# A graph layer over a dense 8192 x 8192 adjacency: loads in chunks of four pieces instead of two, and one projection for all groups

### What is the reference?

```
h = maximum(layernorm(x, eps=1e-5), 0)                  # x: 8192 x 64
deg = sum(adj, axis=1)                                  # adj: 8192 x 8192, zeros and ones, float32
nb_agg = adj @ h / maximum(deg, 1)
out = x + relu(concatenate([h, nb_agg], axis=1) @ W.T)  # W: 64 x 128
```

### What was edited?

A chunk is now four pieces (4 MB) and the ring has four slots. In a whole group a chunk takes every second piece of a run of eight, so that one partition receives 32 KB that lie together in memory, and the 64 feature tiles come in the order which the parts need as well: the second projection and its buffers are gone. For that the prologue copies the transposed h to SBUF a second time in permuted order (`hp_out`, on ScalarE), and projects from there. The parts are aggregated over 512 columns, with even tiles on the upper and odd tiles on the lower 64 partitions of `agg`, and a product with `pair` joins the two (`join`). TensorE aggregates the pieces of the first chunk between the projections of the prologue. The pieces reduced directly are again four in a whole group (chunk 4), four in the first part instead of two, and two in the second, at another place; the last two pieces arrive in halves and quarters. The diff follows in its core.

```diff
-    S = 2
+    S = 4
     SLOTS = RING // S
     CHUNK = S * PIECE
     NP = adj.shape[0] * RING // (NG - 1)
     NCH = NP // S
     TP = NT // NP
     TL = NT // RING
-    LEAD = 4
-    DIRECT = (8, 9)
+    LEAD = 2
+    DIRECT = 4
+    PART_DIRECT = 2
...
     def by_group(a):
-        a = a.rearrange("(g r) (j s) p c -> g (r j) (s p c)", r=NP // RING, s=S)
-        return a.rearrange("g j (q e) -> g j q e", q=P)
+        a = a.rearrange("(g r) (j a v) p c -> g (r j) v a (p c)", r=NP // RING, a=S, v=TL // TP)
+        return a.rearrange("g j v a (b e) -> g j v a b e", b=Q4)
 
     chunks = by_group(adj)
     chunks_ahead = by_group(adj[NP // RING:])
-    last_chunks = adj_parts.rearrange("r (j s) p c -> r j (s p c)", s=S).rearrange("r j (q e) -> r j q e", q=P)
+    last_chunks = adj_parts.rearrange("r (j a) p c -> r j (a p c)", a=S).rearrange("r j (q e) -> r j q e", q=P)
+
+    def chunk(of, g, k):
+        return of[g, k // 2, k % 2]
...
-        KEPT = 5 * C
         ring = sb("ring", [P, RING * PIECE])
         acc = sb("acc", [P, PIECE])
         lead = sb("lead", [P, PIECE])
         proj = sb("proj", [P, NT * D])
-        proj_more = sb("proj_more", [P, NT * D - KEPT])
         h_t = sb("h_t", [P, NT * D])
         x_t = sb("x_t", [P, NT * D])
         agg_sb = sb("agg_sb", [P, C])
         tmp_sb = sb("tmp_sb", [P, C])
         quarters_sb = sb("quarters_sb", [P, C])
-        pick = sb("pick", [P, P])
+        pick = sb("pick", [P, P + D])
+        pair = sb("pair", [P, D])
+        hp_more = sb("hp_more", [P, C])
...
-        def proj_last(tile):
-            at = tile * D
-            return x_t[:, at:at + D] if at < KEPT else proj_more[:, at - KEPT:at - KEPT + D]
...
-        p2_banks = [h_tr, p_mm]
         root = x_tr[0]
 
         quarters = x_tr[1]
         Q = P // 4
+
+
+
+        joined = h_tr[0]
+
+        hp = [[agg_sb, tmp_sb], [quarters_sb, hp_more]]
...
+        HALF, QUARTER = PIECE // 2, PIECE // 4
+        TAIL = ([(2 * i * PIECE, 2 * PIECE) for i in range(4)] + [(i * PIECE, PIECE) for i in range(8, RING - 2)]
+                + [((RING - 2) * PIECE + i * HALF, HALF) for i in range(3)]
+                + [((RING - 1) * PIECE + i * QUARTER, QUARTER) for i in range(2, 4)])
         tail_landed = [sem(f"tail_landed{i}") for i in range(len(TAIL))]
 
-        PART_DIRECT = (11, 12)
-        TAIL_DIRECT = (7, 8)
-
-        CLOSED = RING - 4
+
+        TAIL_DIRECT = (6, 7)
+        CLOSED = 8
         WHOLE = LAST * NP
-        FOLDED = WHOLE + RING + CLOSED + 7
+        FOLDS = 2 * (RING - CLOSED) - 2
+        FOLDED = WHOLE + RING + CLOSED + FOLDS + 1
...
             for k in range(SLOTS):
-                sp.dma_start(slot(k), chunks[0, k]).then_inc(slot_landed[k], 16)
+                sp.dma_start(slot(k), chunk(chunks, 0, k)).then_inc(slot_landed[k], 16)
...
                     ahead = k + SLOTS
-                    reload(g, k, chunks[g, ahead] if ahead < NCH else chunks_ahead[g, ahead - NCH])
+                    reload(g, k, chunk(chunks, g, ahead) if ahead < NCH else chunk(chunks_ahead, g, ahead - NCH))
             for k in range(NCH):
                 ahead = k + SLOTS
-                reload(LAST - 1, k, chunks[LAST - 1, ahead] if ahead < NCH else last_chunks[0, ahead - NCH])
+                reload(LAST - 1, k, chunk(chunks, LAST - 1, ahead) if ahead < NCH else last_chunks[0, ahead - NCH])
```

ScalarE and VectorE:

```diff
+            def hp_out(c):
+
+                if c >= 2:
+                    act.wait_ge(projected, (c - 1) * BPC)
+                for b in range(BPC):
+                    act.wait_ge(h_transposed, c * BPC + b + 1)
+                    for v in range(2):
+                        src = h_tr[b][:, :].rearrange("f (a v b s) -> f v a b s", a=2, v=2, s=S)[:, v]
+                        dst = hp[c % 2][v][:, :].rearrange("f (s a b) -> f a b s", s=S, a=S)[:, 2 * b:2 * b + 2]
+                        nc.scalar.copy(dst, src).then_inc(hp_ready, 1)
+
             def h_out(c):
                 copy_out(c, h_transposed, h_tr, h_t, h_t_ready)
 
@@ -245,48 +275,46 @@
             square(2)
             x_out(2)
             root_of_var(1)
+            hp_out(0)
             h_out(0)
             p_out(0)
             x_out(3)
             square(3)
             root_of_var(2)
+            hp_out(1)
             h_out(1)
             p_out(1)
             root_of_var(3)
+            hp_out(2)
             h_out(2)
             p_out(2)
+            hp_out(3)
             h_out(3)
             p_out(3)
...
-            def copy_aggregate(used, n, width):
+            def copy_aggregate(used):
                 act.wait_ge(pieces_used, used)
-                nc.scalar.copy(agg_sb[:, 0:width], agg[:, 0:width]).then_inc(agg_read, 1)
-
-            def copy_quarters(n, width):
+                nc.scalar.copy(agg_sb[:, :], agg[:, :]).then_inc(agg_read, 1)
+
+            def copy_quarters(n):
                 act.wait_ge(acc_read, n + 2)
-                nc.scalar.copy(quarters_sb[:, 0:width], quarters[:, 0:width]).then_inc(quarters_read, 1)
+                nc.scalar.copy(quarters_sb[:, :], quarters[:, :]).then_inc(quarters_read, 1)
 
             with act.Fori(0, LAST - 1) as g:
-                copy_aggregate(g * NP + NP, g, C)
-                copy_quarters(g, C)
+                copy_aggregate(g * NP + NP)
+                copy_quarters(g)
                 act.wait_ge(finished, g + 2)
                 act.dma_start(out[g], x_t[:, bass.ts(g, C)]).then_inc(out_stored, 16)
-            act.wait_ge(out_stored, 16 * (LAST - 1))
-            for f in range(CH * BPC):
-                act.wait_ge(projected_last, f + 1)
-                at = f * C
-                dst = x_t[:, at:at + C] if at < KEPT else proj_more[:, at - KEPT:at - KEPT + C]
-                nc.scalar.copy(dst, p2_banks[f // 2 % 2][f % 2][:, :]).then_inc(proj_last_ready, 1)
-            copy_aggregate(WHOLE, LAST - 1, C)
-            copy_quarters(LAST - 1, C)
+            copy_aggregate(WHOLE)
+            copy_quarters(LAST - 1)
             act.wait_ge(finished, LAST + 1)
             act.dma_start(out[LAST - 1], x_t[:, (LAST - 1) * C:LAST * C]).then_inc(out_stored, 16)
-            copy_aggregate(WHOLE + RING, LAST, PC)
-            copy_quarters(LAST, PC)
+            copy_aggregate(WHOLE + RING)
+            copy_quarters(LAST)
             act.wait_ge(finished, LAST + 2)
             act.dma_start(out[LAST][:, 0:PC], x_t[:, LAST * C:LAST * C + PC]).then_inc(out_stored, 16)
-            copy_quarters(LAST + 1, PC)
-            copy_aggregate(WHOLE + 2 * RING, LAST + 1, PC)
+            copy_quarters(LAST + 1)
+            copy_aggregate(WHOLE + 2 * RING)
             act.wait_ge(finished, LAST + 3)
             act.dma_start(out[LAST][:, PC:C], x_t[:, LAST * C + PC:NG * C]).then_inc(out_stored, 16)
...
-            def rest_of_group(g, before):
-                for k in range(LEAD, NCH):
-                    if k in DIRECT:
+            def rest_of_group(g, before, first=LEAD, end=NCH, direct=DIRECT):
+                for k in range(first, end):
+                    if k == direct:
                         continue
                     dve.wait_ge(slot_landed[k % SLOTS], landed(g, k))
-                    if k == LEAD:
+                    if k == first:
                         dve.wait_ge(acc_read, g + 1)
-                    accumulate(acc, lead if k == LEAD else acc, of_slot(k), before + k * S,
-                               past=S * len(DIRECT) if k + 1 == DIRECT[0] else 0)
-
-            def finish(n, width, columns):
+                    accumulate(acc, lead if k == first else acc, of_slot(k), before + k * S,
+                               past=S if k + 1 == direct else 0)
+
...
-                nc.vector.tensor_tensor(tmp, agg_sb[:, 0:width], tmp, ALU.mult).then_inc(finish_chain, 1)
+                dve.wait_ge(*ready)
+                nc.vector.tensor_tensor(tmp, aggregated[:, 0:width], tmp, ALU.mult).then_inc(finish_chain, 1)
...
-            open_group(LAST, WHOLE)
-            finish(LAST - 1, C, slice((LAST - 1) * C, LAST * C))
-            done, so_far = WHOLE + LEAD * S, lead
-            for m in range(LEAD, SLOTS):
-                dve.wait_ge(slot_landed[m], landed(LAST, m))
-                if m == LEAD:
-                    dve.wait_ge(acc_read, LAST + 1)
-                for j in of_slot(m):
-                    if j in PART_DIRECT:
-                        continue
-                    past = len(PART_DIRECT) if j + 1 == PART_DIRECT[0] else 0
-                    accumulate(acc, so_far, [j], done, past)
-                    done, so_far = done + 1 + past, acc
-
-
+            open_group(LAST, WHOLE, 1)
+            finish(LAST - 1, slice((LAST - 1) * C, LAST * C), agg_sb, (agg_read, LAST))
+            rest_of_group(LAST, WHOLE, first=1, end=SLOTS, direct=PART_DIRECT)
+
+
+            done = WHOLE + RING
             dve.wait_ge(tail_landed[0], 16)
             accumulate(lead, piece(0), [1], done)
```

(305 more changed lines are left out.)

20 lines of the change are left out of this document (11 added, 9 removed).

### Where does the old version spend its time?

One profiled execution on the slowest core, in us unless ns is written; L12 is line 12 of the kernel. 1 busy time (PEld: TensorE's weight loads), 2 busy tenths in 40 slices (PEclk: granted clock), 3 DMA queues, 4 the chain that ended last, 5 costly groups with the idle time before them and its releaser, 6 DMA issues.

```text
span 652.3 us, 7345 instructions
## 1 busy us (share of the span) xinstructions
PE 545.4 (84%) x2984; PEld 199.8 (31%) x2984; DVE 564.2 (86%) x307; ACT 34.5 (5%) x60; POOL 1.8 (0%) x14
## 2 busy tenths in 40 slices
PE   3799999797886978879698797878879789988896
PEld 3643332222221222222222222222222226444553
DVE  6899998969899698996989969898898969889797
ACT  5510000000000000000000000000000002000000
POOL 1000000000000000000000000000000000000000
PEclk9899999999999999999999999999999999999999
DMA  8999999999999999999999999999999999999993
GB/s 349 429 426 425 427 431 423 432 431 423 432 431 423 432 431 423 431 432 423 431 431 424 431 431 424 430 426 431 429 431 424 427 431 425 428 428 426 427 417 129
DMA packets 21503, 272.92 MB, mean 418 GB/s; under 512 B 2672, under 2 KB 2928, under 8 KB 4720
## 3 DMA queue, kind: packets, MB, share of 16 engines
q1 hardware_dynamic: 19872, 270.54, 97.7%
q10 hardware_dynamic: 1616, 2.16, 0.9%
HBM read 270.60 MB, written 2.10 MB: 418 GB/s over the span
## 4 chain that ended last, share of the span: by engine, by line
DMA 69%; PE 26%; DVE 3%; ACT 1%; issue 1%; SPq 0%; DVEq 0%
DMA ring<-adj 58%; PE agg L516 20%; DMA ring<-adj_parts 10%; PE x_tr L526 3%; PE p_mm L478 1%; DVE lead L357 1%; DMA proj<-x 1%; DVE proj L315 1%; PE p_mm L490 1%; PE h_tr L490 1%; DVE var L322 1%; DVE proj L333 0%; DVE neg_mean L312 0%; PE x_tr L464 0%; DVE tmp_sb L384 0%
## 5 line engine op out<-in xcount | busy, mean ns | idle before, releaser
L516 PE MATMUL agg<-ring,proj 128*64 128x512 f32 x1792 | 403.9, 597 | 69.8 <-DMA ring<-adj 68.3
L357 DVE TENSOR_TENSOR acc<-acc,ring 128x2048 f32<-128x2048 f32 x143 | 327.8, 2292 | 46.0 <-DMA ring<-adj 39.5
L516 PEld LDWEIGHTS agg<-ring,proj 128*64 128x64 f32 x1792 | 122.7, 137 | 348.0 <-issue 219.4
L357 DVE TENSOR_TENSOR lead<-lead,ring 128x2048 f32<-128x2048 f32 x50 | 114.6, 2292 | 25.1 <-DMA ring<-adj 18.3
L516 PE MATMUL agg<-ring,x_t 128*64 128x256 f32 x320 | 36.7, 382 | 3.9 <-DMA ring<-adj_parts 3.1
L526 PE MATMUL x_tr<-ring,ones 128*32 128x512 f32 (+1 forms) x288 | 31.2, 551 | 9.0 <-DMA ring<-adj 7.7
L263 ACT COPY agg_sb<-agg 128x512 f32<-128x512 f32 (+1 forms) x9 | 4.8, 539 | 475.4 <-PE agg L516 475.4
L516 PEld LDWEIGHTS agg<-ring,x_t 128*64 128x64 f32 x320 | 23.0, 137 | 18.6 <-DMA ring<-adj_parts 4.0
L384 DVE RECIPROCAL tmp_sb<-tmp_sb 128x512 f32<-128x512 f32 (+1 forms) x9 | 27.0, 2998 | 0.3
L516 PE MATMUL agg<-ring,proj_more 128*64 128x256 f32 x192 | 22.7, 383 | 3.6 <-DMA ring<-adj_parts 3.6
L357 DVE TENSOR_TENSOR lead<-ring 128x2048 f32<-128x2048 f32 x9 | 20.6, 2290 | 1.8 <-DMA ring<-adj 1.3
(11 more groups left out here) (61 smaller groups left out, 119.9 us busy)
## 6 DMA issues: line engine op xcount, KB each, us to landing
ring<-adj SPq DMA_DIRECT2D x112, 2048.0 KB, 33.4
ring<-adj_parts SPq DMA_DIRECT2D x12, 2048.0 KB, 33.4
ring<-adj_parts SPq DMA_DIRECT2D x7, 1024.0 KB, 32.4
proj<-x SPq DMA_DIRECT2D x4, 512.0 KB, 5.7
out<-x_t ACTq DMA_DIRECT2D x7, 256.0 KB, 9.6
ring<-adj_parts SPq DMA_DIRECT2D x1, 512.0 KB, 31.1
ring<-adj_parts SPq DMA_DIRECT2D x2, 256.0 KB, 27.5
out<-x_t ACTq DMA_DIRECT2D x2, 128.0 KB, 4.3
```

The source lines that it names most:

```text
L357: nc.vector.tensor_tensor(to[:, :], so_far[:, :], piece(j), ALU.add).then_inc(pieces_added, grown)
L516: last = nc.tensor.matmul(agg[half * D:(half + 1) * D, 0:width], weights(first + t), at[:, t, half, :], start=(first + t == 0), stop=(firs ...
```

### How long did it take before?

| | |
|---|---|
| time, median of 3 runs | 654.17 us (654.12 to 654.22) |
| the profiled execution: time / span | 654.14 us / 652.3 us |
| TensorE busy (matmul) | 545.4 us (84%) |
| VectorE busy | 564.2 us (86%) |
| ScalarE busy | 34.5 us (5%) |
| mean granted clock of TensorE | 0.993 |
| HBM read, mean rate over the span | 270.60 MB, 418 GB/s |
| loads of 2048 KB / 1024 KB, issue to landing | 33.4 us / 32.4 us (median) |

### Did it help?

The kernel took 2397.8 us (median of 6 runs) against 654.19 us: a ratio of 3.66, with an interval of 3.65 to 3.68. One of the six runs took 3171.1 us, at a granted clock of 1.00; it is in the median and not in the ratio, and what made it longer is not known. The span of the profiled execution is 2397.2 us, its mean granted TensorE clock 0.633.

What follows compares the result with a forecast made beforehand. The prediction took the kernel to be bound by its loads, 16 fully busy DMA engines at 429 GB/s. It summed 654.2 - 6 (longer rows) + 1 (starved queue) = 649 and predicted 649.5 us, range 645 to 656.

Steps and rivals of the forecast that it cites:

- a chunk of 4 MB was to land in about 9.7 us: Ring of four slots: VectorE adds a chunk in 4 x 2.29 us against about 9.7 us for its landing.
- strongest way to slower: Whole groups: 4 MB slots return late, queue dry about a microsecond in each of eight groups, 661 us; slower had 0.15.
- Longer rows: Adjacency loads: 32 KB rows save a further 0.02 to 0.03 us per MB, 5 to 7 us over 256 MB.
- a cost per row: Loads: 2.62, 2.50 and 2.44 us per MB at 4, 8 and 16 KB rows looked like a fixed cost per row.
- The first reload: Prologue: needed near 46 us, with both engines' starts delayed by up to 6 us; 0 to 2 us lost.
- The sixteen copies on ScalarE: Prologue: sixteen more copies at some 0.4 us delay VectorE's first sum and TensorE's first aggregation by up to 6 us.
- The end: Last sums run back to back on VectorE from 638.46 us, TensorE's last aggregation hardly behind; nothing taken off.
- The joining product: End of the kernel: the product hides behind the 1.75 us reciprocal.
- the chain of last sums on VectorE: End of the kernel: the back-to-back sums from 638.46 us form a chain that stays the same length.
- The removed second projection: It lies where the loads already ran at full rate, so removing it brings nothing.

### Why was the prediction wrong?

**Main cause.** The forecast was 649.5 us; the kernel took 2397.8 us, because each load of a whole group ran on 4 of the 16 DMA engines. The change describes the source of a chunk as 4 slabs of 32 rows, and a load was dealt out over as many engines as that outermost dimension allowed. With only the two dimensions swapped (32 x 4 rows, the same rows from the same addresses) the kernel took 656.6 us. With 8 slabs it took 1523.5 us at a DMA share of 0.50. With an outermost dimension of 4 put on the kernel before, where it had been 128, that kernel took 2344.1 us. The closing packets (one for each engine that works on a load) count 16, 16, 8 and 4 engines for outermost dimensions of 32, 128, 8 and 4. The Trainium skill, "DMA: Bandwidth & Descriptors", section "Why a DMA increments its semaphore by 16 and not by 1", states the rule: the engines used are the largest number up to 16 that divides the slowest dimension, other than 1, of both source and destination. The runs agree: for a destination of 128 partitions it gives 4, 8 and 16 engines for 4, 8 and 32.

**The step that failed: a chunk of 4 MB was to land in about 9.7 us.** The prediction took the rate of the kernel before, 429 GB/s on 16 engines, and changed only the length of a row. It read the diff's source view for the 32 KB rows and not for the dimension outside them. Four engines moved 109 GB/s, so a chunk took 4.19 MB / 109 GB/s = 38.5 us. The 235 MB of the whole groups take 2155 us at that rate instead of 548, 1607 us more. The rest of the 1744 us lies at the two ends of that stretch: 60 and 73 GB/s up to 200 us (by estimate 8 MB behind the 109 GB/s, some 73 us), and 158 GB/s from 2200 to 2300 us, where the last group's loads follow the slow ones. Its strongest way to slower, a queue run dry by late slots (661 us), had the wrong mechanism: the queue always held work, for four engines.

**Longer rows: right in size, with the cause not separated.** Forecast were 0.02 to 0.03 us less per MB from rows of 32 KB, which makes 433 to 435 GB/s, and 5 to 7 us less. With each chunk in one stretch of memory, and so on 16 engines, the steady rate from 100 to 560 us was 432 against 428 GB/s; over some 500 us that is 500 x 4 / 432 = 4.6 us. Where the first slot also came back in time (the kernel of 650.64 us, below), the last load ended 5.5 us earlier than before, at 637.5 instead of 643.0 us. One support of the forecast was weak: it read a cost per row from 400 GB/s in the loads of x, and the same loads, untouched, read 373 and 381 GB/s in the later kernels. The chunk of 4 MB and the 32 KB row came together, so what share of this the row has, and what the fewer closing packets have, was not separated.

**The first reload: seen as a risk, counted too small.** The prediction allowed 0 to 2 us. In the kernel with each chunk in one stretch of memory the reload went out at 50.39 us, after the first four chunks had landed; from 40 to 60 us the loads moved 334 instead of 427 GB/s, 4.3 us lost. The time was 654.69 us, equal to the kernel before (ratio 1.0007, 0.9997 to 1.0017): gain and loss cancelled. With the last pieces of the first chunk aggregated ahead of the last projection, the reload went out at 44.29 us and the kernel took 650.64 us (ratio 0.9953, 0.9935 to 0.997). The prediction had looked at when both engines start, while what counts is when the slower one ends: TensorE aggregated two of the four pieces after its last projection. The sixteen copies on ScalarE were named as the delay. Leaving them out, with TensorE reading every fourth column of h, gave 656.97 us, as each projection grew from 2.05 to 4.1 us; that run neither blames nor clears the copies.

**The end: counted as nothing, and it cost about 1.6 us.** The joining product hides behind the reciprocal, as was said: from there to the end of the span it took 5.4 us instead of 5.2. But the chain of last sums on VectorE was to stay the same length, and the change makes it 14 additions of half pieces at 1.2 us instead of 6. In the kernel of 650.64 us they run without a pause until 641.1 us, and the span ends 10.9 us after the last load; before it was 9.3 us. So of the 5.5 us by which the loads ended earlier, 3.9 us were left in the span. That the longer chain is the cause is read from the trace; no run shortens it. In the change as written this is lost beside the 1744 us. The removed second projection was counted as nothing; no run separates it.

So the idea of the change is worth about 0.5% here (650.64 us) if its loads use all engines and the first slot comes back in time; as written it costs a factor of 3.66.

### What carries over to other kernels?

Read the source and destination of each load as dimensions from the outside in, before any estimate by bytes: an outermost dimension of 4 in front of 32 rows cost three quarters of the bandwidth, and swapping the two dimensions, or laying the data out so that the 128 rows stand outermost, gave it back. On a profile the sign is a DMA share that stands still at 4/16 or 8/16 while the compute engines wait for loads; the number of packets tells how many engines closed each load. When the slots of a ring get larger, ask when the first slot is given back, by the engine that is last with it, and order that work ahead of what nothing waits for.

### What did the runs show of the hardware that was not expected?

- Loads on few engines started slowly, at an unchanged DMA share. Four engines (share 0.25) moved 60 GB/s from 10 to 100 us and 109 from 200 to 2200 us; eight (share 0.50) moved 113 GB/s from 100 to 200 us and 216 only after 800 us. With the outermost dimension of four put on the kernel before (loads of 2 MB, rows of 16 KB) it was 57 GB/s from 10 to 20 us and already 107 from 80 to 100 us. The cause is open.
- With four engines SyncE was held by issuing itself. The instruction that issues a reload took 22.4 us at the median in the kernel after the change, and 18.6 us with the outermost dimension of four put on the kernel before. It took 0.62 us with an outermost dimension of 8, 0.54 us with 32 and 0.33 us with 128. What it waits for is not shown.
- TensorE's granted clock was 0.62 on the mean from 200 to 2200 us, between its levels of 1.2 and 2.4 GHz, in a stretch where TensorE was busy a quarter of the time between waits; over the span it was 0.95 to 0.99 in the kernels that were fed by 16 engines. Both engines waited for the loads there, so the loads set the time and not the clock.
- At a granted clock of 1.00 a 128 x 128 float32 weight load took 192 ns from adjacent columns, 196 ns from every second and 329 ns from every fourth. At a granted clock of 0.50 the one from every fourth column still took 329 ns (20 to 24 us, in the kernel without the copies), and the one from adjacent columns 333 ns at 0.51 (20.7 to 24 us, in the kernel with them): the slower clock cost the load from every fourth column nothing.
